# Softmax denominators of an attention: which sums GpSimd adds up before the ones-matmuls, and where these stand

### Which function is being tuned?

```python
def _L1_attn_ref(x, Wq, Wkv_down, Wk_up, Wv_up, Wo):
    b, t, _ = x.shape
    q = (x @ Wq.T).reshape(b, t, N_HEADS, HEAD_DIM)
    kv_latent = x @ Wkv_down.T
    k = (kv_latent @ Wk_up.T).reshape(b, t, N_HEADS, HEAD_DIM)
    v = (kv_latent @ Wv_up.T).reshape(b, t, N_HEADS, HEAD_DIM)
    scale = HEAD_DIM ** (-0.5)
    scores = jnp.einsum('bqhd,bkhd->bhqk', q, k) * scale
    attn = jax.nn.softmax(scores, axis=-1)
    out = jnp.einsum('bhqk,bkhd->bqhd', attn, v)
    out = out.reshape(b, t, N_HEADS * HEAD_DIM)
    return out @ Wo.T
```

### What was edited?

GpSimd now adds after units 1, 2, 3, 5 and 7 of a phase instead of 1, 3, 5 and 7. After unit 1 it adds units 0 and 1, after units 2 and 3 it adds the one unit to the same sum in place, after 5 and 7 it adds a pair as before. A phase then has three sums for each head instead of four. The ones-matmuls of a sum stand directly behind the weighted sums of unit 3, 5 or 7, that is at the end of the score work of units 4, 6 and 0 of the next phase, and no longer between two heads' scores. ScalarE's waits before it writes over a probability buffer follow the new batches.

```diff
+        ADDED_BY = {1: 0, 2: 1, 3: 2, 5: 3, 7: 4}
+        BATCHES = len(ADDED_BY)
+        SET_OF = {1: 0, 2: 0, 3: 0, 5: 1, 7: 2}
+        SETS = 3
+        SUMMED_BEHIND = (3, 5, 7)
...
+        def batch_of(at):
+
+            p, r = divmod(at, KT)
+            return BATCHES * p + ADDED_BY[r if r in ADDED_BY else r + 1]
+
+        def unit_sum(s, j):
+
+            return pair_sums[(HG * s + j) % len(pair_sums)]
...
-            def add_pair(pair):
-
-                first, second = (probs_of(2 * pair + k) for k in range(2))
+            def add_unit(at):
+
+                p, r = divmod(at, KT)
+                s = SETS * p + SET_OF[r]
                 for j in range(HG):
-                    pool.wait_ge(A1.ex, HG * (2 * pair + 1) + j + 1)
-                    if pair > 1 and j == 0:
-                        pool.wait_ge(A1.pv, pair - 1)
-                    if pair and j == 2:
-                        pool.wait_ge(A1.pv, pair)
-                    nc.gpsimd.tensor_tensor(pair_sum(pair, j), first[:, j, :], second[:, j, :],
-                                            ALU.add).then_inc(A1.sm, 1)
-
-            for pair in range(PAIRS):
-                add_pair(pair)
...
+                    pool.wait_ge(A1.ex, HG * at + j + 1)
+                    total = unit_sum(s, j)
+                    if r in (2, 3):
+                        pool.wait_ge(A1.sm, HG * (batch_of(at) - 1) + j + 1)
+                        nc.gpsimd.tensor_tensor(total, total, probs_of(at)[:, j, :], ALU.add).then_inc(A1.sm, 1)
+                        continue
+                    if s > 1 and j == 0:
+                        pool.wait_ge(A1.pv, s - 1)
+                    if s and j == 2:
+                        pool.wait_ge(A1.pv, s)
+                    nc.gpsimd.tensor_tensor(total, probs_of(at - 1)[:, j, :], probs_of(at)[:, j, :], ALU.add).then_inc(A1.sm, 1)
+
+            for at in range(UNITS):
+                if at % KT in ADDED_BY:
+                    add_unit(at)
...
-            def prob_sums(pair):
-                part = pair % (KT // 2)
-                pe.wait_ge(A1.sm, HG * (pair + 1))
-                if part == 0 and pair:
-                    pe.wait_ge(A1.oc, 2 * pair // KT)
+            def prob_sums(s):
+                p, part = divmod(s, SETS)
+                pe.wait_ge(A1.sm, HG * (batch_of(KT * p + SUMMED_BEHIND[part]) + 1))
+                if part == 0 and s:
+                    pe.wait_ge(A1.oc, p)
                 for j in range(HG):
-                    last = mm(ps[HD * j:HD * j + HD, 5, :], ones[:, :], pair_sum(pair, j),
-                              start=(part == 0), stop=(part == KT // 2 - 1))
+                    last = mm(ps[HD * j:HD * j + HD, 5, :], ones[:, :], unit_sum(s, j),
+                              start=(part == 0), stop=(part == SETS - 1))
                 last.then_inc(A1.pv, 1)
...
-                        if j == 1 and at % 2 and at > 1:
-                            prob_sums(at // 2 - 1)
                     if at:
                         weighted_sums(at - 1)
+                        p, r = divmod(at - 1, KT)
+                        if r in SUMMED_BEHIND:
+                            prob_sums(SETS * p + SUMMED_BEHIND.index(r))
...
             def exps(G, n, j):
...
-                if n % 2 == 0 and pair:
-
-                    act.wait_ge(A1.sm, HG * (pair - 1) + j + 1)
+                if unit_at > 1 and n % KT != 1:
+
+                    act.wait_ge(A1.sm, HG * batch_of(unit_at - 2) + j + 1)
...
             def sums_out(q):
-                act.wait_ge(A1.pv, KT // 2 * (q + 1))
+                act.wait_ge(A1.pv, SETS * (q + 1))
```

More of the change, by code:

```diff
@@ L440, in macaron_kernel @@
         PHASES = UNITS // KT
-        PAIRS = UNITS // 2
+        ADDED_BY = {1: 0, 2: 1, 3: 2, 5: 3, 7: 4}
[3 more added lines that the diff above has]
+        SUMMED_BEHIND = (3, 5, 7)
         SC_BANKS = 3
@@ L470, in probs_of @@
             return hb[:, at % 2 * HG * CH:(at % 2 + 1) * HG * CH].rearrange("p (j q) -> p j q", j=HG)
-        def pair_sum(pair, j):
-            return pair_sums[(HG * pair + j) % len(pair_sums)]
+        def batch_of(at):
[3 more added lines that the diff above has]
+            return pair_sums[(HG * s + j) % len(pair_sums)]
         def maxima_before(p):
@@ L719, in _ @@
                 pow_ln(A1, n, n % 2)
-            def add_pair(pair):
-                first, second = (probs_of(2 * pair + k) for k in range(2))
+            def add_unit(at):
+                p, r = divmod(at, KT)
+                s = SETS * p + SET_OF[r]
                 for j in range(HG):
-                    pool.wait_ge(A1.ex, HG * (2 * pair + 1) + j + 1)
-                    if pair > 1 and j == 0:
-                        pool.wait_ge(A1.pv, pair - 1)
-                    if pair and j == 2:
-                        pool.wait_ge(A1.pv, pair)
-                    nc.gpsimd.tensor_tensor(pair_sum(pair, j), first[:, j, :], second[:, j, :],
-                                            ALU.add).then_inc(A1.sm, 1)
-            for pair in range(PAIRS):
-                add_pair(pair)
-                if pair == PAIRS - 6:
+                    pool.wait_ge(A1.ex, HG * at + j + 1)
[12 more added lines that the diff above has]
+                    add_unit(at)
+                if at == UNITS - 11:
                     pow_ln(F1B, 0)
-                if pair == PAIRS - 4:
+                if at == UNITS - 7:
                     pow_ln(F1B, 1)
@@ L1160, in _ @@
                 attend(G)
-            weighted_sums(2 * PAIRS - 1)
-            prob_sums(PAIRS - 1)
+            weighted_sums(UNITS - 1)
+            prob_sums(SETS * PHASES - 1)
             pe.wait_ge(f1_kept, 64)
@@ L1402, in exps @@
                 at = HG * (G * UN + n) + j
-                pair = (G * UN + n) // 2
+                unit_at = G * UN + n
                 act.wait_ge(A1.sc, at + 1)
-                if n % 2 == 0 and pair:
-                    act.wait_ge(A1.sm, HG * (pair - 1) + j + 1)
+                if unit_at > 1 and n % KT != 1:
+                    act.wait_ge(A1.sm, HG * batch_of(unit_at - 2) + j + 1)
                 A(probs_of(G * UN + n)[:, j, :], ps[:, at % SC_BANKS, :], ACT.Exp, scale=HD ** -0.5).then_inc(A1.ex, 1)
```

### What does the profiler show before the change?

One profiled execution on the slowest core, in us unless ns is written; L12 is line 12 of the kernel. 1 busy time (PEld: TensorE's weight loads), 2 busy tenths in 40 slices (PEclk: granted clock), 3 DMA queues, 4 the chain that ended last, 5 costly groups with the idle time before them and its releaser, 6 DMA issues.

```text
span 844.9 us, 11565 instructions
## 1 busy us (share of the span) xinstructions
PE 739.8 (88%) x3404; PEld 462.5 (55%) x3439; DVE 579.3 (69%) x1519; ACT 521.1 (62%) x911; POOL 528.0 (62%) x461
## 2 busy tenths in 40 slices
PE   3899998753799999989987699999998999778897
PEld 2677776532577776666665344444444443236665
DVE  5647358799865465577678777786876878746763
ACT  3887886421587887866652266566564565754665
POOL 5789797511498886866672064565664666745666
PEclk9899999865799999999996599999999999989999
DMA  9100030000000000000006610070070030000000
GB/s 238 35 0 0 1 124 1 1 0 0 1 1 0 0 1 1 0 2 0 1 0 138 138 26 2 2 150 2 0 151 2 2 126 2 1 1 1 12 13 25
DMA packets 20089, 25.34 MB, mean 30 GB/s; under 512 B 5788, under 2 KB 14408, under 8 KB 19784
## 3 DMA queue, kind: packets, MB, share of 16 engines
q1 hardware_dynamic: 18744, 24.60, 11.5%
q10 hardware_dynamic: 1264, 0.14, 0.1%
q0 software_dynamic: 32, 0.00, 0.0%
HBM read 8.35 MB, written 3.67 MB: 14 GB/s over the span
## 4 chain that ended last, share of the span: by engine, by line
PE 56%; DVE 26%; ACT 6%; issue 5%; POOL 3%; DMA 1%; ACTq 0%; SPq 0%; DVEq 0%; POOLq 0%; another core or an unknown queue 0%
PE ps L1090 7%; PE ps L1102 6%; PE ps L1053 6%; PE ps L747 6%; PE ps L748 5%; PE ps L749 5%; PE ps L836 4%; PE ps L839 4%; PE ps L837 4%; PE ps L1112 3%; DVE mc L1871 3%; DVE hb L1691 3%; DVE mc L1866 2%; DVE xn L1527 2%; PE ps L828 1%
## 5 line engine op out<-in xcount | busy, mean ns | idle before, releaser
L664 POOL TENSOR_TENSOR qst<-hb,qst 128x512 fp32r<-128x512 f32 x144 | 187.3, 1305 | 64.0 <-ACT qst L1244 61.4
L1408 ACT ACTIVATE hb<-ps 128x512 f32<-128x512 f32 x256 | 142.1, 598 | 89.9 <-PE ps L1090 73.0
L1244 ACT ACTIVATE qst<-hb 128x512 fp32r<-128x512 f32 x240 | 151.1, 630 | 60.5 <-DVE hb L1691 59.6
L1691 DVE TENSOR_TENSOR hb<-hb,ps 128x512 f32<-128x512 f32 x192 | 130.1, 685 | 74.5 <-ACT hb L1235 35.1
L1871 DVE TENSOR_REDUCE mc<-ps 128x1 f32<-128x512 f32 x224 | 139.8, 677 | 42.4 <-PE ps L1053 42.3
L664 POOL TENSOR_TENSOR kst<-hb,qst 128x512 fp32r<-128x512 f32 x96 | 124.6, 1307 | 45.9 <-ACT qst L1244 45.3
L730 POOL TENSOR_TENSOR acc<-hb 128x512 f32<-128x512 f32 x65 | 82.6, 1288 | 95.4 <-ACT hb L1408 95.4
L1235 ACT ACTIVATE hb<-ps,b1T 128x512 f32<-128x512 f32 x160 | 109.8, 687 | 22.9 <-PE ps L749 22.3
L1090 PE MATMUL ps<-qst,kst 98*128 98x512 f32 x256 | 111.1, 448 | 6.3 <-DMA qst<-mt 3.5
L1090 PEld LDWEIGHTS ps<-qst,kst 98*128 98x128 f32 x256 | 48.2, 192 | 89.3 <-ACT hb L1408 58.0
L837 PE MATMUL ps<-qst,kst 128*128 128x512 f32 x240 | 95.2, 397 | 0.0
(11 more groups left out here) (297 smaller groups left out, 1392.4 us busy)
## 6 DMA issues: line engine op xcount, KB each, us to landing
qst<-qk SPq DMA_DIRECT2D x48, 128.0 KB, 2.4
kst<-qk SPq DMA_DIRECT2D x48, 128.0 KB, 2.4
ffn_split<-qst SPq DMA_DIRECT2D x1, 1920.0 KB, 6.0
qst<-ffn_split SPq DMA_DIRECT2D x1, 1920.0 KB, 8.0
x<-in_L_attn_x_dram SPq DMA_DIRECT2D x2, 512.0 KB, 6.4
hb<-in_L_ffn_w_dram SPq DMA_DIRECT2D x1, 1024.0 KB, 7.7
out_dram<-x SPq DMA_DIRECT2D x4, 256.0 KB, 2.3
ffn_split<-kst SPq DMA_DIRECT2D x1, 640.0 KB, 9.1
```

Of the source, the lines that this page charges most:

```text
L664: nc.gpsimd.tensor_tensor(hidden_lo[u % SLOTS], hslot(S, u, True), hidden_hi[u % SLOTS].bitcast(F32), ALU.subtract).then_inc(hid_lo, 1)
L1244: A(hidden_hi[u % SLOTS], hslot(S, u, True), ACT.Copy).then_inc(hid_hi, 1)
L1408: A(probs_of(G * UN + n)[:, j, :], ps[:, at % SC_BANKS, :], ACT.Exp, scale=HD ** -0.5).then_inc(A1.ex, 1)
L1691: V.tensor_tensor(hslot(S, u, True), hslot(S, u, False), ps[:, G_BANKS[f.gate(u) % 2], :], ALU.mult).then_inc(S.gated, 1)
```

### What were the times without the change?

| | before |
|---|---|
| time, median of 3 | 851.49 us (850.89 to 852.92) |
| the profiled execution, its own time | 846.65 us |
| its span in the trace | 844.9 us |
| mean granted TensorE clock | 0.943 |
| TensorE busy | 739.8 us (88%) |
| VectorE busy | 579.3 us (69%) |
| ScalarE busy | 521.1 us (62%) |
| GpSimd busy | 528.0 us (62%) |
| one stretch of attention, 580 to 612 us: TensorE / VectorE / ScalarE / GpSimd busy | 31.43 / 24.08 / 19.68 / 20.05 us |
| granted clock in that stretch | 1.00 |

### What did the forecast say?

TensorE's own order was taken as the bound inside attention. Waits of 3 + 9 us and 3 us for the last phase make 15; with 3 given back, 851.5 + 15 - 3 = 863.5 us, range 857 to 869.

### What happened to the run time?

Change in run time: +1.2%.

| | before | after |
|---|---|---|
| time, median | 851.6 us (850.73 to 853.5) | 862.12 us (857.64 to 866.97) |
| ratio after / before | | 1.0122, 95% interval 1.0092 to 1.0152 |
| profiled execution: own time / span | 846.65 / 844.9 us | 858.52 / 856.7 us |
| TensorE / VectorE / ScalarE / GpSimd busy | 739.8 / 579.3 / 521.1 / 528.0 us | 738.4 / 578.7 / 519.8 / 567.5 us |
| mean granted clock | 0.943 | 0.933 |

The kernel is 1.2% slower. TensorE's busy time is lower by only 1.4 us, GpSimd's higher by 39.5 us (32 additions more). The profiled execution of before was one of its fastest, so the two spans differ by 11.8 us where the medians differ by 10.5.

The account below looks back on a forecast made before the run.

Parts of the forecast that it names:

- Wait in phases 3 to 6: Unit 4 of the four phases without projections: ones-matmuls wait for GpSimd's third unit of additions, next pair 2.1 us late, 9 us together.
- Wait in the three phases with projections: Same wait in phases that still carry projections: GpSimd's next pair 1.1 us late each, 3 us together.
- Last phase: The last of the eight phases, with less TensorE work, loses some 2.7 us, entered in the sum as 3.
- Given back by the second half of a phase: Unit 5 loses its group, units 6 and 0 gain one: about 0.4 us back per phase, 8 x 0.4 = 3 us.
- The other side: Wait in unit 4 mostly hidden, only the dropped group and joined ones count: about 842 us; chance of faster 0.05.
- the dropped group: One of four groups of ones-matmuls per phase, 0.96 us each on TensorE: alone it would give 8 x 0.96 = 7.7 us.

### Why was the prediction right in the whole, and where its terms were off?

**The main cause.** Attention runs in 8 phases, a phase in 8 units of some 3.54 us for TensorE, one for each tile of keys. The kernel became 10.5 us slower (851.6 to 862.12 us) because GpSimd now adds after three units in a row, 14.9 us of additions, and TensorE, which runs in order, stands in unit 4 of a phase for up to 2.88 us until the last of them is done. With the ones-matmuls of that sum moved one unit later and nothing else changed the kernel took 852.31 us; with the middle unit's additions left out, 848.0 us; in both the wait was gone, and a middle phase (3 or 5, which carry nothing but attention) fell from 32.65 us to 30.4 to 30.5. The place next to the weighted sums is not the cause: four pairs with their ones-matmuls in that place took 851.49 us. Nor is the number of additions by itself, since the kernel with the ones-matmuls one unit later still makes all of them. In the last phase the same row of additions costs by another way: it stretches a chain of small VectorE operations for which TensorE waits, by 3.3 us.

**The forecast time, 863.5 us, came out 1.4 us too high, from errors that partly cancel, so that the nearness is in part luck.** The sum has an error of its own: four phases at 2.1 us are 8.4, not 9, and the terms without rounding give 862.7 us. These are the terms, with what the profiled executions show:

- *Wait in phases 3 to 6: forecast +2.1 us each, measured +1.2 in a phase at full clock.* The mechanism was right, two of its numbers were too large. The additions were taken as 15.4 us, which is twelve single durations of 1.28 us, but the starts of neighbouring ones lie 1.24 us apart and twelve take 14.91 us (661.91 to 676.82). From the ones-matmuls to the next scores 1.4 us was estimated; it is 0.99 us (676.88 to 677.87).
- *Wait in the three phases with projections: forecast +1.1 each, measured about 0.* The first addition of unit 5 came 17.2 us after that of unit 1 (521.93 to 539.13), where before it was 17.0 (520.29 to 537.30). It is the same two numbers again: with the measured ones the prediction's own sum gives 17.2 us, and its 18.1 us was 0.9 too long.
- *Clock: not forecast.* Behind the wait in phases 3 and 4 the granted clock was 0.50 and 0.53, the scores ran at 1.2 GHz, and the phase grew by another 1.2 to 1.4 us; behind the same wait in phases 5 and 6 it was 1.00. With eight needless matmuls put into the wait the clock stayed at 1.00 in all four phases, and phase 3 fell from 33.83 to 32.68 us. That a wait which comes back in each round can throttle TensorE each time is told in the Trainium skill, "TensorE: Matmul & The Clock Gate", section "HAM oscillation — how this bites in real kernels"; two of four phases here agree, two do not. It fits that the changed kernel's runs spread over 9.3 us (857.64 us at a mean clock of 0.939 to 866.97 at 0.928) and those with the filled wait over 2.0, though these were only four.
- *Last phase: forecast +2.7 us for want of TensorE work, measured +3.9 (27.84 to 31.70), for another reason.* The size was near, the mechanism was not. VectorE there runs the routing of the next FFN in small operations, many with both inputs in SBUF. While GpSimd adds, such an operation ends only at the end of an addition: three that took 0.21, 0.19 and 0.18 us took 1.31, 1.30 and 1.30. The chain from the logits to the split gates begins 7.3 us after the phase's first addition in both kernels, and grew from 14.3 us (727.04 to 741.39) to 17.6 us (735.02 to 752.65). TensorE waits for its end, 4.66 us before and 4.33 us after, so the chain set the length of the phase both times, and its 3.3 us are 3.3 of the 3.9. In the eight profiled kernels it took 14.3 to 15.0 us where this phase has pairs and 17.3 to 17.7 where it has the row of three units. What TensorE itself lost ahead of it, by a wait of 1.62 us at the ones-matmuls and by a lower clock (0.54 from 735.0 to 745.4, against 0.68 from 735.25 to 745 before), was hidden in the 4.33 us. The Trainium skill, "SBUF — State Buffer", section "Who interferes with whom", states that a VectorE instruction with two SBUF inputs contends with a GpSimd instruction that reads SBUF, and that the contention is an exclusive lock. The durations here, which match an addition's 1.28 us, agree.
- *Given back by the second half of a phase: forecast -0.4 us each (-3 for eight), measured about 0 in most.* The intervals from the first addition for unit 5 to the next phase changed by +0.3, +0.5, -0.1, +0.3, -1.6, +0.3 and -0.3 us in phases 0 to 6. A joined group costs nearly what a separate one did: unit 0 grew from 3.54 us (before, 615.32 to 618.86) to 4.41 (688.94 to 693.35), so 0.87 us against 0.96. And what unit 7 saved is lost again at the phase change, where the wait for the transfer of the maxima grew from 0.86 to 2.02 us.

**The other side** was that the wait would be hidden, with 842 us. Kernels without the wait came out 5 to 6 us above that: the one without the middle additions took 848.0 us, and the one with the ones-matmuls one unit later, and pairs in the last two phases, where VectorE's small operations are, took 846.76 us, ratio to before 0.9956 (0.9939 to 0.9972). So the dropped group is worth something: a middle phase with the ones-matmuls one unit later is 0.8 us shorter than before (31.14 to 30.36) and 1.0 us shorter than with four pairs in the new place (31.36), about the 0.96 us that a group took. The change as made spends more than that on the wait.

What stays open: why the clock fell behind the wait in two phases and not in the two others, and what makes up the last 0.6 of the 3.9 us of the last phase. The price of that phase in the kernel's time is also less sure than in the traces: with the change in the last phase alone the kernel took 852.93 us, ratio 1.0028 (1.0009 to 1.0046), and with pairs everywhere 1.0004 (0.9985 to 1.0023), which overlap.

### What carries over to other kernels?

An engine's mean load (GpSimd: 62% before) does not tell whether it can take more; look at the longest row of its work between two deadlines, here 14.9 us, where TensorE stood at the ones-matmuls 12.1 us after the first addition (661.91 to 674.04). If the row can't be shortened, put the consumer behind the next piece of other work: moving one group of ones-matmuls by a unit gave back 9.8 of 10.5 us. Then look at who else touches the busy engine's resources, since small VectorE operations on a serial chain pay for a long row of GpSimd's.

### What did the runs show of the hardware?

- The granted clock fell to half behind a wait of 2.88 us in two phases and not behind waits of 2.84 to 2.87 us in two others of the same execution; filling some 1.7 us of it with matmuls kept it at full in all four. A shorter wait can do it too: with pairs everywhere and the ones-matmuls behind the weighted sums, a wait of 1.92 us for VectorE's maxima in phase 6 was followed by 0.50.
- A VectorE operation of 8 columns took 2.35 us beside two GpSimd additions without a gap: it began 0.16 us behind the first and ended with the second. It did not get in between them, whereas in the last phase three such operations in a row took one addition's length each.
- The profiler's durations of neighbouring GpSimd additions overlap: 1.25 to 1.31 us each, but 1.24 us from start to start. Sums for a row are better taken from starts.
